# A decoder of six stages on one core: the causal and latent projections as products of 16-bit halves, and the narrow elements' projections in three items

## The chip, the core and the metric

The kernel runs on one core of one Trainium2 chip. The metric is the device time of one launch in microseconds (us). Three runs of the kernel before were timed; a fourth was recorded by the hardware profiler, and all rows below are of that one. The granted clock is the clock of TensorE (PE) that the chip allowed in a stretch; it has two levels here, full (2.4 GHz, shown as 1.00) and half (1.2 GHz, shown as 0.50).

## The reference, cut to what matters

`x` has the shape (4, 512, 128), `ctx` (4, 154, 128). Six stages follow one another, each as `x = layernorm(x + stage(x))`: windowed self attention (16 heads of 8), cross attention to `ctx` (16 heads of 8), a feed-forward with local attention and a routed heavy branch, block-causal attention (16 heads of 64), latent cross attention (16 heads of 64, whose keys are the 154 rows of `ctx` and the 512 rows of `x`), and a mixture of 8 experts. The change touches the projections of the first two and of the causal and the latent stage. Those last two compute:

```python
# causal
xn = (x - mean) / sqrt(var + EPS) * g + b
q, k, v = split(xn @ w_qkv, 3)                 # 128 -> 3 x 1024
dots = einsum('bhid,bhjd->bhij', q, k) * 64**-0.5
attn = softmax(where(frame_i >= frame_j, dots, -inf))
out = concat_heads(attn @ v) @ w_out + b_out
# latent
m, lat = layer_norm(ctx) * gm + bm, layer_norm(x) * gl + bl
q = lat @ Wq
k, v = split(concatenate([m, lat]) @ Wkv, 2)   # keys: 154 + 512
out = concat_heads(softmax(q k^T * 64**-0.5) @ v) @ Wout
```

## The kernel before

The program is one loop of two turns. A turn takes two batch elements (j = 0, 1) through all six stages. Within a turn every engine walks one common list of items, `order`, and does its own part of each item; the list is sorted by times that are written out by hand, so nothing is reordered at run time, and an engine that waits in one item holds up all its later ones.

In each turn of the profile the stages stand, from the span's start: loads and features to 19 us, the narrow stages (self and cross attention) to 216, the feed-forward to 420, the causal stage to 624, the latent stage to 1016, the experts to 1120. The second turn is the same.

**The narrow stages** go by windows of a nominal 12.0, one for each quad (four heads of an element). `beside_put(window, at, item)` places the items. In window n the quad's scores are made (`quad_score`, PE L978 to L990), the row maxima taken (DVE L1826, the "peaks"), and in window n+1 the maxima are turned (`crest`, PE L998, copied by ACT L1576), the scores made again transposed with the maxima subtracted (`dots`, PE L1016/L1020) and exponentiated (ACT L1595), then multiplied with the values (PE L1041). Ahead of an element's first quad stands its "prep", one item (L496 for self, L487 for cross): PE makes the q product (L923), the k product (L926) and the v products (L929, for cross L932 too). All of them take the one single-bank PSUM lane `misc` in turn (self j = 0 has a spare lane for k and v), so each product waits until the one before is taken out of the bank: q by DVE (L1785), which ACT then copies to 16 bits (L1559) and DVE subtracts from (L1787); k by ACT (L1563, L1564) with DVE's low half behind it (L1790); v by DVE (L1796).

**The causal and latent stages** go by "duos" (two heads), 16 to a stage and turn. `across_put` places their items. PSUM is a ring of three slots of two banks; beside it there are `misc` for the crests and a bank for sums. For duo n: `duo_project` multiplies the normalised tokens (`xn_t`, 32-bit) with q and k weights (32-bit; PE L1289, L1290, and L1287 for the 154 `ctx` rows), ACT writes the high 16-bit halves of q and k (L1514, L1515), DVE the low ones (L1869, L1871); `duo_score` (PE L1312, L1317) multiplies halves in three products (high·high, high·low, low·high), DVE takes maxima (L1881), POOL reduces them to two 16-bit halves (L2189, L2190), `duo_crest` (PE L1324) turns them and ACT copies (L1528); `duo_dots` makes the scores again transposed (PE L1337, L1342), ACT exponentiates (L1537); `duo_sum` multiplies with values (PE L1361); POOL adds up the exponentials (L2202 to L2217), the denominators are a product with ones (PE L1373, L1375), DVE takes their reciprocal (L1893) and POOL multiplies with it (L2224, the "settle"). The values come from `duo_value` items (PE L1299), two banks each, in the windows ahead of and within an element; those of causal j = 0 come earlier from the item "value" (PE L1069) at the end of the feed-forward. "normal" (ACT L1492 to L1501) scales the turned tokens out of PSUM into `xn_t` and `cn_t`.

The weights lie in two arenas, `w_a` and `w_b`, of which later stages reuse the columns.

```python
def duo_project(st, n, piece):
    ...
    banks = slot2("duo project", st, n, piece)
    if piece:
        pe.matmul(banks[0][:, 0:C], k_weight(st, p), cn_t[j][:, :], start=True, stop=True).then_inc(duo_projected, 1)
        return
    pe.matmul(banks[0][:, :], q_weight(st, p), xn_t[j][:, :], start=True, stop=True)
    pe.matmul(banks[1][:, :], k_weight(st, p), xn_t[j][:, :], start=True, stop=True).then_inc(duo_projected, 1)
```

Of the kernel before, what the change touches and what calls it, by code (L numbers as in the profile page):

```python
# [15 lines left out]
P = 128  # L16
T = S // P
J = 2
# [117 lines left out]
def decoder(nc, i, out):  # L136
# [9 lines left out]
    with ctx:  # L146
# [87 lines left out]
        w_ql5, w_kv5, w_o5 = part(w_a, 0, [1024]), part(w_a, 1024, [2048]), part(w_a, 3072, [8, D])  # L234
        w_s1, w_s3, w_s2 = part(w_a, 4096, [HID]), part(w_a, 4352, [HID]), part(w_a, 4608, [2, D])
        w_qkv4, w_o4 = part(w_b, 0, [3072]), part(w_b, 3072, [8, D])
# [58 lines left out]
        duo_least = sem("duo_least")  # L295
        duo_scored, duo_peaked, duo_split = sem("duo_scored"), sem("duo_peaked"), sem("duo_split")
# [166 lines left out]
        for n, (st, j, g) in enumerate(quads):  # L463
# [16 lines left out]
            if g == 3 and n < len(quads) - 1:  # L480
# [4 lines left out]
                if st is self_:  # L485
                    beside_put(n + 3, late + 1.4, "features", cross, j)
                    beside_put(n + 3, late + 3.4, "prep", cross, j)  # L487
# [100 lines left out]
        for st in (causal, latent):  # L588
            for j in range(J):
# [12 lines left out]
                if (st, j) != (causal, 0):  # L602
# [33 lines left out]
        def q_weight(st, p):  # L636
            p %= st.H // 2
            w = {"light": w_ql, "heavy": w_qh, "causal": w_qkv4, "latent": w_ql5}[st.name]
            return w[:, p * P:(p + 1) * P]

        def k_weight(st, p):
            p %= st.H // 2
            w = {"light": w_kvl, "heavy": w_kh, "causal": w_qkv4[:, 1024:2048], "latent": w_kv5}[st.name]
            return w[:, p * P:(p + 1) * P]

        def v_weight(st):
            return {"light": w_kvl[:, 512:1024], "heavy": w_vh, "causal": w_qkv4[:, 2048:3072],
                    "latent": w_kv5[:, 1024:2048]}[st.name]
# [36 lines left out]
        def store_free(eng, st, u):  # L685
# [6 lines left out]
            else:  # L692
# [3 lines left out]
                   "causal": 64 ** -0.5, "latent": 64 ** -0.5}  # L696
        OUT_BIAS = {"self": BP1, "cross": BO2}
# [86 lines left out]
        with nc.Fori(0, B // J) as turn_:  # L784
            with nc.Block() as block:
# [53 lines left out]
                def _(pe):  # L839
# [17 lines left out]

                    def features(st, j):
# [52 lines left out]
                    def narrow(st, j):  # L911
# [10 lines left out]
                        bk = fill(misc, (st.name, "q", j))  # L922
                        pe.matmul(bk[:, :], w[:, 0, :], x_t[j][:, :], start=True, stop=True).then_inc(misc.ready, 1)  # L923
                        ln = narrow_lane(st, j)
                        bk = fill(ln, (st.name, "k", j))
# [1376 lines left out]
```

## Time and profile before

| what | us |
|---|---|
| three timed runs, median (lowest to highest) | 2240.5 (2237.87 to 2257.58) |
| the profiled run, device time | 2245.67 |
| its span in the trace | 2244.1 |
| mean granted clock over the span | 0.936 |
| busy: PE / DVE / ACT / POOL | 1979.2 / 1290.1 / 885.0 / 855.2 |

The busy shares are means over stages with different limits; PE is busy for 88% of the span. A matmul with 32-bit operands is recorded twice (x2 in a row is one instruction of the program).

### The profile page before, as it was taken

The page shows a single profiled execution, that of the slowest core. Times are in us where ns is not written, and L with a number is a line of the kernel's source. Part 1 is how long each engine was busy: PE and PEld are TensorE (multiplying, and loading weights), DVE is VectorE, ACT ScalarE, POOL GpSimd, SP SyncE. Part 2 cuts the span into 40 slices and gives each one's busy share as a digit, 9 for nine tenths or more (in the row PEclk, how much of TensorE's full clock was granted, in tenths as well). Part 3 has the DMA queues.
Part 4 walks back from the last instruction along what each step waited for, and adds up shares of the span by engine and source line. Part 5 has one row for each costly group of instructions (what it writes and reads, how often), then busy time and mean ns, then how long its engine had stood idle before and what let it go on. Part 6 is the DMA issues. An engine that isn't in the chain of part 4 may idle for free. (4 is left out here: it accounts for less than half of the span.)

```text
span 2244.1 us, 33158 instructions
## 1 busy us (share of the span) xinstructions
PE 1979.2 (88%) x12808; PEld 850.8 (38%) x12808; DVE 1290.1 (57%) x2673; ACT 885.0 (39%) x1492; POOL 855.2 (38%) x1130
## 2 busy tenths in 40 slices
PE   7988767899999998979889877678999999989798
PEld 2332445444433332325523324454444333323255
DVE  5654784466666546525546547844666665465254
ACT  2654433243434433422135544332434344334221
POOL 3420321144446665650023203211444466657500
PEclk8999888899999999989969998889999999999899
DMA  3000000100001000000030000001000010000000
GB/s 113 1 1 1 1 1 1 45 1 1 1 1 57 1 1 1 1 1 1 7 116 1 1 1 1 1 1 45 1 1 1 1 57 1 1 1 1 1 1 10
DMA packets 24401, 27.03 MB, mean 12 GB/s; under 512 B 2885, under 2 KB 20398, under 8 KB 23726
## 3 DMA queue, kind: packets, MB, share of 16 engines
q1 hardware_dynamic: 24238, 24.83, 3.5%
q8 instruction: 106, 1.74, 0.3%
q14 instruction: 57, 0.47, 0.1%
HBM read 23.77 MB, written 1.05 MB: 11 GB/s over the span
## 5 line engine op out<-in xcount | busy, mean ns | idle before, releaser
L1881 DVE TENSOR_REDUCE peaks<-psum 128x2 f32<-128x1024 f32 (+3 forms) x320 | 308.1, 972 | 271.0 <-PE psum L1312 185.7
L1537 ACT ACTIVATE arena<-psum 128x1024 f32<-128x1024 f32 (+2 forms) x288 | 281.1, 976 | 286.8 <-PE psum L1342 286.7
L1361 PE MATMUL psum<-arena,v_arena 128*64 128x512 f32 (+4 forms) x1280 | 300.0, 556 | 0.4
L1893 DVE RECIPROCAL hx<-psum 128x512 f32<-128x512 f32 x64 | 214.9, 3357 | 112.2 <-PE psum L1375 112.2
L2212 POOL TENSOR_TENSOR arena<-arena 128x512 f32<-128x512 f32 x192 | 239.4, 1268 | 60.0 <-ACT arena L1537 55.4
L1337 PE MATMUL psum<-qk 64*128 64x512 f16 (+4 forms) x1920 | 233.7, 349 | 14.9 <-DVE qk L1867 6.8
L2224 POOL TENSOR_TENSOR o_arena<-o_arena,hx 128x512 f32<-128x512 f32 x64 | 81.3, 1271 | 391.2 <-DVE hx L1893 391.2
L1312 PE MATMUL psum<-qk 64*128 64x512 f16 (+4 forms) x2304 | 209.8, 301 | 8.9 <-DVE qk L1871 7.9
L1826 DVE TENSOR_REDUCE peaks<-psum 128x4 f32<-128x616 f32 (+2 forms) x160 | 149.6, 946 | 98.6 <-PE psum L983 44.7
L2173 POOL TENSOR_SCALAR arena<-arena,rden 128x128 f32<-128x128 f32 (+1 forms) x160 | 84.5, 528 | 312.2 <-DVE rden L1919 312.0
L2147 POOL TENSOR_TENSOR rstd<-ve,neg_half 128x4 f32<-128x4 f32 x40 | 40.7, 1018 | 358.3 <-DVE ve L1737 351.3
L1312 PEld LDWEIGHTS psum<-qk 64*128 64x128 f16 x2304 | 81.8, 94 | 160.1 <-issue 102.3
L1337 PEld LDWEIGHTS psum<-qk 64*128 64x128 f16 (+1 forms) x1920 | 70.2, 94 | 160.9 <-issue 59.9
L2157 POOL TENSOR_SCALAR_AFFINE_SELECT arena<-arena 128x256 f32<-128x256 f32 x192 | 73.1, 410 | 151.7 <-ACT arena L1595 150.4
L1629 ACT ACTIVATE arena<-psum,negmax 128x128 f32<-128x128 f32 (+1 forms) x160 | 62.0, 388 | 158.6 <-DVE negmax L1906 158.4
L1250 PE MATMUL psum<-x_t,w_b 128*128 128x512 f32 x256 | 115.8, 594 | 3.0 <-DVE arena L2059 3.0
L1361 PEld LDWEIGHTS psum<-arena,v_arena 128*64 128x64 f32 (+1 forms) x1280 | 66.4, 135 | 117.8 <-issue 106.9
L1660 ACT ACTIVATE arena<-psum 128x512 f32<-128x512 f32 x72 | 43.0, 597 | 136.7 <-PE psum L1250 131.4
L1595 ACT ACTIVATE arena<-psum 128x768 f32<-128x768 f32 (+1 forms) x96 | 82.8, 882 | 32.5 <-PE psum L1020 31.6
L1111 PE MATMUL psum<-qk 128*128 128x128 f32 (+1 forms) x320 | 81.4, 356 | 13.7 <-ACT arena L1629 12.2
L1514 ACT ACTIVATE qk<-psum 128x512 f16<-128x512 f32 x64 | 38.2, 597 | 136.3 <-PE psum L1290 136.3
L1906 DVE TENSOR_REDUCE negmax<-psum 128x1 f32<-128x128 f32 (+1 forms) x160 | 50.3, 315 | 72.4 <-PE psum L1111 68.0
(301 smaller groups left out, 3407.0 us busy)
## 6 DMA issues: line engine op xcount, KB each, us to landing
w_b<-in_w_e SPq DMA_DIRECT2D x4, 1024.0 KB, 7.0
w_b<-in_w_qkv SPq DMA_DIRECT2D x2, 1536.0 KB, 9.3
w_a<-in_w_kv SPq DMA_DIRECT2D x2, 1024.0 KB, 6.4
x_t<-in_x_t SPq DMA_DIRECT2D x4, 256.0 KB, 3.0
x<-in_x SPq DMA_DIRECT2D x4, 256.0 KB
w_a<-in_w_kvl SPq DMA_DIRECT2D x2, 512.0 KB, 4.5
w_b<-in_w_o SPq DMA_DIRECT2D x2, 512.0 KB, 10.5
w_a<-in_w_ql SPq DMA_DIRECT2D x2, 512.0 KB, 3.5
```

Source lines behind the costliest of these rows:

```text
L1111: mm = pe.matmul(s[:, 0:w], q[:, t * P:(t + 1) * P], keys[:, k0:k0 + w], start=True, stop=True)
L1250: pe.matmul(bk[:, :], w[:, c * P:(c + 1) * P], x_t[j][:, :], start=True, stop=True).then_inc(ln.ready, 1)
L1312: mm = pe.matmul(banks[h][:, c0:c0 + k1 - k0], q[own, a, t * P:(t + 1) * P], keys[own, b, k0:k1], start=(e == 0 and (a, b) == (0, 0)), sto ...
L1337: pe.matmul(banks[h][0:k1 - k * P, c0:c0 + q1 - q0], keys[own, a, k * P:k1], q[own, b, q0:q1], start=(e == 0 and (a, b) == (0, 0)), stop=T ...
L1361: mm = pe.matmul(sums_bank[64 * h:64 * h + 64, q0:q1], v_wide[0:rows_, k, P * p + 64 * h:P * p + 64 * h + 64], dense[n % 2][0:rows_, h, at ...
L1537: act.activation(dense[n % 2][0:rows_, :, c0:c1], psum[0:rows_, at:at + 2, 0:c1 - c0], ACT.Exp).then_inc(duo_exp, 1)
L1595: act.activation(dst, src, ACT.Exp).then_inc(dots_exp, 1)
L1826: dve.tensor_reduce(dst, src, AXX, ALU.max, negate=True).then_inc(quad_peaked, 1)
L1881: ins = dve.tensor_reduce(dst, src, AXX, ALU.max, negate=True)
L1893: dve.reciprocal(share[n % 2], bk[:, :]).then_inc(misc.free, 1)
L2173: pool.tensor_scalar(pr, pr, rden[:, ug % 2, t:t + 1], 1.0, ALU.mult, ALU.mult).then_inc(probs_ready.sem, 1)
L2212: ins = pool.tensor_tensor(t[:, h, :], t[:, h, :], e[:, h, item * S:(item + 1) * S], ALU.add)
```

## The change

1. **Causal and latent projections.** The weights of the two stages are loaded 512 columns further along their arena. Six new items "halve" to a stage turn them, 512 columns at a time, into 16-bit halves that are written behind: ACT writes the high half of 256 times the weight, DVE the low half (256·w − high) by a `scalar_tensor_tensor`; the item of chunk c waits for DVE to be done with chunk c−1, whose place it overwrites. Those of the causal stage stand in narrow windows 10 to 15 at 8.8, those of the latent stage in causal windows 8 to 13 at 10.0. "normal" now writes a 32-bit copy and a high half (ACT, two operations; four for latent, with the `ctx` rows), and DVE subtracts to get the low half (one operation; two for latent). `duo_project`, `duo_value` and the causal "value" item make each 32-bit product from three 16-bit ones (`halves_product`); PE waits for both sets of halves in the place of the loads and the normal. The copies out of PSUM carry the factor 1/256.
2. **Narrow projections.** "prep" is three items (0: q, 1: k, 2: v with the low half of k). For self j = 1 they stand in window 1 at 5.6, 8.6 and 11.2 instead of 1.3; for cross at 3.4, 5.9 and 8.4 after the same base instead of all at 3.4. For self j = 0 they stand together at the start as before.

SP's loads keep their order but for addresses; POOL's work is the same.

```diff
-        w_ql5, w_kv5, w_o5 = part(w_a, 0, [1024]), part(w_a, 1024, [2048]), part(w_a, 3072, [8, D])
+        w_ql5, w_kv5, w_o5 = part(w_a, 512, [1024]), part(w_a, 1536, [2048]), part(w_a, 3584, [8, D])
...
-            beside_put(j, 1.3, "prep", self_, j)
-        order = [("warm", self_), ("prep", self_, 0), ("lay", self_, 0, 0), ("lay", self_, 0, 1)]
+            for k, at in enumerate((5.6, 8.6, 11.2)):
+                beside_put(j, at, "prep", self_, j, k)
+        for c in range(6):
+            beside_put(10 + c, 8.8, "halve", causal, c)
+        order = [("warm", self_), *(("prep", self_, 0, k) for k in range(3)), ("lay", self_, 0, 0), ("lay", self_, 0, 1)]
...
+        for c in range(6):
+            across_put(8 + c, 10.0, "halve", latent, c)
...
+                    def halves_product(dst, a, b):
+
+                        for x_, y_ in HALVES:
+                            mm = pe.matmul(dst, a[:, x_, :], b[:, y_, :], start=(x_, y_) == (0, 0), stop=(x_, y_) == (1, 0))
+                        return mm
...
-            pe.matmul(banks[0][:, :], q_weight(st, p), xn_t[j][:, :], start=True, stop=True)
-            pe.matmul(banks[1][:, :], k_weight(st, p), xn_t[j][:, :], start=True, stop=True).then_inc(duo_projected, 1)
+            halves_product(banks[0][:, :], q_weight(st, p), xn_halves[j])
+            halves_product(banks[1][:, :], k_weight(st, p), xn_halves[j]).then_inc(duo_projected, 1)
...
+                    def halve(st, c):
+
+                        act.wait_ge(w_loaded[st.name], 16 * w_loads[st.name])
+                        n_w, _ = halved(st, 0, c)
+                        if n_w > 1:
+                            act.wait_ge(weights_halved, n_w - 1)
+                        act.activation(w_halves[st.name][:, c, 0, :], w_whole[st.name][:, c, :], ACT.Copy, scale=W_SCALE).then_inc(weights_high, 1)
...
+                    def halve(st, c):
+                        n_w, _ = halved(st, 0, c)
+                        dve.wait_ge(weights_high, n_w)
+                        dve.scalar_tensor_tensor(w_halves[st.name][:, c, 1, :], w_whole[st.name][:, c, :], W_SCALE, w_halves[st.name][:, c, 0, :], ALU.mult, ALU.subtract).then_inc(weights_halved, 1)
```

How the order of instructions moves is shown at three places.

ACT at the start of the second narrow window (self j = 1's prep; L1559/L1618 is the high half of q, L1563 and L1564/L1611 and L1612 take k out, L1576/L1630 copies the first quad's crest, L1572/L1626 is the lay of the next quads, L1595/L1649 the exponentials). Before:

```order
L1572 ACTIVATE o_arena<-psum 128x1024
L1559 ACTIVATE v_arena<-ho 128x512
L1563 ACTIVATE v_arena<-psum,cols 128x512
L1564 ACTIVATE ho<-psum,cols 128x512
L1576 ACTIVATE xs<-psum 128x512
L1572 ACTIVATE v_arena<-psum 128x1024
L1595 ACTIVATE arena<-psum 128x2x512 x2
L1595 ACTIVATE arena<-psum 128x2x384 x3
```

Now:

```order
L1626 ACTIVATE o_arena<-psum 128x1024
L1630 ACTIVATE xs<-psum 128x512
L1626 ACTIVATE v_arena<-psum 128x1024
L1649 ACTIVATE arena<-psum 128x2x512 x2
L1618 ACTIVATE v_arena<-ho 128x512
L1649 ACTIVATE arena<-psum 128x2x384 x2
L1611 ACTIVATE v_arena<-psum,cols 128x512
L1612 ACTIVATE ho<-psum,cols 128x512
L1649 ACTIVATE arena<-psum 128x2x384
L1626 ACTIVATE o_arena<-psum 128x1024
```

The three operations of the prep have moved from ahead of the crest to between the exponentials.

PE in a causal window, from a duo's first dots over the denominators of the duo before to the projection (L1289, L1290, now L883) and the next dots. Before:

```order
L1337 MATMUL psum<-qk 128x512 x6
L1342 MATMUL psum<-ho,arena 128x512 x2
L1373 MATMUL psum<-arena,ones_f 64x128 x2
L1375 MATMUL psum<-arena,ones_f 64x384 x2
L1289 MATMUL psum<-xn_t,w_b 128x512
L1290 MATMUL psum<-xn_t,w_b 128x512
L1337 MATMUL psum<-qk 128x384 x6
L1342 MATMUL psum<-ho,arena 128x384 x2
```

Now:

```order
L1372 MATMUL psum<-qk 128x512 x6
L1377 MATMUL psum<-ho,arena 128x512 x2
L1408 MATMUL psum<-arena,ones_f 64x128 x2
L1410 MATMUL psum<-arena,ones_f 64x384 x2
L883 MATMUL psum<-xn_t,w_b 128x512 x6
L1372 MATMUL psum<-qk 128x384 x6
L1377 MATMUL psum<-ho,arena 128x384 x2
```

The place of the projection is the same; two instructions became six.

DVE in one of the cross attention's windows, where a halving stands (L1841; L1773/L1846 is a copy for the routing, L1826/L1904 the row maxima, the two behind them split the maxima into halves). Before:

```order
L1773 COPY route<-psum 2x512
L1826 TENSOR_REDUCE peaks<-psum 128x2x2
L1831 CAST peaks_x<-peaks 128x16
L1832 TENSOR_TENSOR peaks_x<-peaks,peaks_x 128x16
L1826 TENSOR_REDUCE peaks<-psum 128x2x2 x2
```

Now:

```order
L1846 COPY route<-psum 2x512
L1841 SCALAR_TENSOR_TENSOR w_b<-w_b 128x512
L1904 TENSOR_REDUCE peaks<-psum 128x2x2
L1909 CAST peaks_x<-peaks 128x16
L1910 TENSOR_TENSOR peaks_x<-peaks,peaks_x 128x16
L1904 TENSOR_REDUCE peaks<-psum 128x2x2 x2
```

The halving stands ahead of the quad's last maxima.

## Rows read from the trace of the kernel before

**Rows 1.** Stretches: causal, latent. Start:end, length, busy PE, PEld, DVE, ACT, POOL, clock, DMA share, GB/s.
```profile
420.00:624.00 204.00, 196.85 (x1567) 83.31 (x1567) 135.97 (x175) 83.73 (x122) 86.03 (x96) 1.00 0.04 13
624.00:1016.00 392.00, 364.67 (x2286) 119.32 (x2285) 213.96 (x247) 152.39 (x198) 235.63 (x217) 0.97 0.03 9
```
**Rows 2.** Timeline, a causal window without values. Start, length, engine, line, operation, [idle before].
```profile
468.23 3.36 DVE L1893 RECIPROCAL hx<-psum 128x512 f32<-128x512 f32 x1 [1.10 <-PE psum L1375]
471.67 1.27 POOL L2224 TENSOR_TENSOR o_arena<-o_arena,hx 128x512 f32<-128x512 f32 x1 [5.61 <-DVE hx L1893]
...
475.88 0.24 POOL L2190 TENSOR_TENSOR peaks_x<-peaks,peaks_x 128x8 bf16<-128x8 f32 x1
...
476.17 0.40 PE L1324 MATMUL psum<-ident_bf,peaks_x 128*128 128x128 bf16 x4
...
479.29 1.13 PE L1289 MATMUL psum<-xn_t,w_b 128*128 128x512 f32 x2
...
479.48 3.36 DVE L1893 RECIPROCAL hx<-psum 128x512 f32<-128x512 f32 x1 [1.10 <-PE psum L1375]
...
480.26 1.02 PE L1290 MATMUL psum<-xn_t,w_b 128*128 128x512 f32 x2
```
**Rows 3.** Timeline, the reciprocals around a causal window with values.
```profile
490.73 3.36 DVE L1893 RECIPROCAL hx<-psum 128x512 f32<-128x512 f32 x1 [1.10 <-PE psum L1375]
...
503.63 3.36 DVE L1893 RECIPROCAL hx<-psum 128x512 f32<-128x512 f32 x1 [1.22 <-PE psum L1375]
```
**Rows 4.** Timeline, latent: a window without values, then one with them.
```profile
734.16 3.36 DVE L1893 RECIPROCAL hx<-psum 128x512 f32<-128x512 f32 x1 [1.00 <-PE psum L1375]
...
749.56 2.48 POOL L2217 TENSOR_TENSOR arena<-arena 26x512 f32<-26x512 f32 x2
...
752.42 1.08 PE L1375 MATMUL psum<-arena,ones_f 128*64 128x512 f32 x4
...
753.62 3.36 DVE L1893 RECIPROCAL hx<-psum 128x512 f32<-128x512 f32 x1 [1.00 <-PE psum L1375]
...
755.05 1.98 PE L1299 MATMUL psum<-w_a,xn_t 128*128 128x512 f32 x4
...
774.99 3.36 DVE L1893 RECIPROCAL hx<-psum 128x512 f32<-128x512 f32 x1 [1.00 <-PE psum L1375]
```
**Rows 5.** Timeline: six 16-bit products of 512 columns; the causal values in the feed-forward's end.
```profile
99.97 1.47 PE L909 MATMUL psum<-ones_of,ident_bf 128*128 128x512 bf16 x6
...
397.62 8.40 PE L1069 MATMUL psum<-w_b,xn_t 128*128 128x512 f32 x16
```
**Rows 6.** Timeline: the prep of self j = 1, the crests behind it, a cross prep.
```profile
31.67 1.13 PE L926 MATMUL psum<-x_t,w_a 128*128 128x512 f32 x2 [2.35 <-DVE ho L1785]
...
32.31 0.69 DVE L1787 TENSOR_TENSOR v_arena<-ho,v_arena 128x512 f16<-128x512 f32 x1 [0.69 <-ACT v_arena L1559]
...
34.15 2.08 PE L929 MATMUL psum<-w_a,x_t 128*128 128x128 f32 x8 [1.36 <-ACT ho L1564]
...
37.55 0.58 PE L998 MATMUL psum<-ident_bf,peaks_x 128*128 128x128 bf16 x4 [0.24 <-DVE v_arena L1796]
...
53.10 0.61 PE L998 MATMUL psum<-ident_bf,peaks_x 128*128 128x128 bf16 x4
...
63.11 0.40 PE L998 MATMUL psum<-ident_bf,peaks_x 128*128 128x128 bf16 x4
...
105.51 0.53 PE L926 MATMUL psum<-c_t,w_a 128*128 128x154 f32 x2 [0.85 <-DVE ho L1785]
```
**Rows 7.** Stretch, a narrow window behind that prep; columns as in rows 1.
```profile
44.00:56.00 12.00, 12.00 (x80) 3.04 (x80) 5.67 (x7) 4.34 (x6) 2.54 (x7) 0.56 0.01 1
```
**Rows 8.** Timeline: four DVE operations with POOL idle, and the same four beside POOL's adds.
```profile
100.33 1.11 DVE L1743 TENSOR_SCALAR x<-y,mv,rstd 128x128 f32<-128x128 f32 x4
...
679.74 5.10 POOL L2212 TENSOR_TENSOR arena<-arena 128x512 f32<-128x512 f32 x4 [0.59 <-ACT arena L1537]
680.80 4.12 DVE L1743 TENSOR_SCALAR x<-y,mv,rstd 128x128 f32<-128x128 f32 x4
```

More of the change, by code:

```diff
@@ L486, in decoder @@
                     beside_put(n + 3, late + 1.4, "features", cross, j)
-                    beside_put(n + 3, late + 3.4, "prep", cross, j)
+                    for k, at in enumerate((3.4, 5.9, 8.4)):
+                        beside_put(n + 3, late + at, "prep", cross, j, k)
                 elif j < J - 1:
@@ L1068, in value @@
                             bk = fill(ln, (st.name, "v", j, n))
-                            pe.matmul(bk[0:m, :], src, v_weight(st)[:, c:c + 512], start=True, stop=True).then_inc(ln.ready, 1)
+                            if st is causal:
+                                halves_ready(st, j)
+                                mm = halves_product(bk[0:m, :], xn_halves[j][:, :, k * P:(k + 1) * P], w_halves[st.name][:, 4 + c // 512, :, :])
+                            else:
+                                mm = pe.matmul(bk[0:m, :], src, v_weight(st)[:, c:c + 512], start=True, stop=True)
+                            mm.then_inc(ln.ready, 1)
                             use[st.name, "v", j, n % 2] = (ln, ln.filled)
@@ L1551, in gather, with narrow @@
                         keep(hot_qt[j])
-                    def narrow(st, j):
+                    def narrow(st, j, piece):
                         m = J * (st is cross) + j
                         n = S if st is self_ else C
-                        act.wait_ge(misc.free, misc.at[st.name, "q", j])
-                        if m:
-                            act.wait_ge(halves_made, 2 * m)
-                        act.activation(q_halves[m % 2][:, 0, :], q_full, ACT.Copy).then_inc(high_made, 1)
+                        if piece == 2:
+                            return
+                        if piece == 0:
+                            prep_high(st, j, m)
+                            return
                         ln = narrow_lane(st, j)
@@ L1564, in narrow, with prep_high @@
                         act.activation(k_full[:, 0:n], bk[:, 0:n], ACT.Identity, bias=bias).then_inc(ln.free, 1)
+                    def prep_high(st, j, m):
+                        act.wait_ge(misc.free, misc.at[st.name, "q", j])
+                        if m:
+                            act.wait_ge(halves_made, 2 * m)
+                        act.activation(q_halves[m % 2][:, 0, :], q_full, ACT.Copy).then_inc(high_made, 1)
                     def lay(st, n, side):
@@ L1607, in value @@
                             if n % 2 == 0:
-                                keep(v_store(st, j)[0:m, k, c:c + 512], ln=use[st.name, "v", j, 0][0], note=(st.name, "v", j, n))
+                                keep(v_store(st, j)[0:m, k, c:c + 512], scale=1.0 / W_SCALE if st is causal else 1.0, ln=use[st.name, "v", j, 0][0], note=(st.name, "v", j, n))
                     def project(st, p):
@@ L2104, in _ @@
                             value(st, *k)
+                        elif what == "normal":
+                            normal(st, *k)
+                        elif what == "halve":
+                            halve(st, *k)
                         elif what == "project":
```

128 lines of the change are left out of this document (83 added, 45 removed).

## Prediction, made before the changed kernel ran

> **What bounds the kernel now.** I read the stretches by stage first, then the timeline of single windows, then the rows of the preps. In the stages that the change touches most, PE is busy for 196.85 of 204 us (causal) and 364.67 of 392 us (latent), at a granted clock of 1.00 and 0.97 [rows 1]. That alone would say that every saved PE microsecond is a saved microsecond, but a mean over a stage hides that its windows have two kinds. A causal window without values lasts 479.48 − 468.23 = 11.25 us from one reciprocal to the next [rows 2], the next one 490.73 − 479.48 = 11.25 again [rows 2, 3], and one with a value pair 503.63 − 490.73 = 12.90 [rows 3]. In the first kind I see a closed loop: the denominators (L1375) release DVE's reciprocal (3.36 us), that releases POOL's settle (1.27), behind it POOL does its adds and splits the peaks (L2190, ends 476.12), and at 476.17 PE starts the crest (L1324), on which the dots and the next denominators hang [rows 2]. The projection at 479.29 stands behind the denominators and is not in this loop. So PE has work for nearly the whole 11.25, but the loop would hold that period alone. What is longer than the loop, 12.90 − 11.25 = 1.65 in a value window, is PE's own.
>
> Latent is alike: a window without values has 753.62 − 734.16 = 19.46, one with values 774.99 − 753.62 = 21.37. Its loop is shorter than the window by the pause between POOL's last add (749.56 + 2.48 = 752.04) and the denominators on PE (752.42), 0.38 us [rows 4]; of that I count 0.24 as to be had, as the next window's other ends are not all free.
>
> In the narrow stages the prep of self j = 1 stands out: PE stops 2.35 us ahead of k and 1.36 ahead of v [rows 6], and behind these stops the granted clock is low: 0.56 over 44 to 56 us, with PE busy for all of the 12.00 [rows 7]. The crests come at 37.55, 53.10 and 63.11: 15.55 for the first quad, 10.01 for the next [rows 6].
>
> **The change part by part,** per turn (a turn is half the run, and both are alike).
>
> *One product.* The 32-bit product of 512 columns takes 0.97 us in place (480.26 − 479.29) [rows 2], a value pair 1.98 [rows 4]. A 16-bit product of 512 columns takes 1.47/6 = 0.245, the first included [rows 5]; three are 0.65 to 0.74. Whether three with changing weights keep this pace isn't in these rows: the lower bound is no gain at all (0.97 against 0.97), the upper 0.97 − 0.65 = 0.32 each. I take 0.25, nearest to the 16-bit rows. A q and k pair then saves 0.5, a value pair 0.5, the `ctx` piece, with 154 of 512 columns, somewhat less: 0.17.
>
> *Causal.* Seven windows of the first kind gain nothing, as the loop covers the saving. Six windows with values gain 1.0 each (under the 1.65 that they stand above the loop): 6.0. Two windows with other PE work (end and normal items) gain 0.5 each: 1.0. At the start of the stage and in its last window nothing is beside PE: I estimate 1.2 each, the savings of a window and a bit: 2.4. Sum 9.4.
>
> *Latent.* Four windows without values: 0.24 each, 1.0. Eight with values 0.5 + 0.5 + 0.17 = 1.17, under the 1.91 that they stand above: 9.4. Two with values and a stall of their own I take at 0.9, two with the end items at 0.67 (no values): 3.1. Sum 13.5.
>
> *Causal values of j = 0.* Eight products take 8.40 us, 1.05 each [rows 5]. The copies out of two single banks hold them to some 0.75 to 0.85 each afterwards: 1.6, between 0 and 8 × 0.32 = 2.6.
>
> *Self j = 1's prep, set apart.* The stops of 2.35 + 1.36 = 3.7 go, if other products fill them. The first quad's interval becomes like the next: 15.55 − 10.01 = 5.5 less, if the clock stays up. The v products at the low clock (2.08 for 4 products, twice the full clock's) leave the path: 1.0. Sum 10. The projections still have to be made, now between dots; bounds are 3.7 (only the stops) and 13 (the q, k and v products quite hidden). What is late next is the pair of the quad's dots and DVE's maxima, which make up the 10.01.
>
> *The two cross preps.* A stop of 0.85 ahead of k [rows 6] and a like one ahead of v go; with a little of the clock I take 1.5 each, between 0.8 and 2.5: 3.
>
> *The new work.* A halving is one ACT copy and one DVE operation of 512 columns; the rows have the same form in the prep, 0.69 for DVE, which waited 0.69 for ACT [rows 6]. Twelve a turn: 12 × 1.38 = 16.6 if all of it were on the path, 0 if none. The ones in narrow windows stand ahead of the last maxima on DVE, and PE's crest waits for those; the maxima have some slack, so I charge 0.4 each for six: 2.5. Those in causal windows, with the longer normals, 1: ACT is busy for only 83.73 of 204 us there, DVE for 135.97 [rows 1]. If this cover is gone, 16.6 is the price of the halvings, and 6 subtractions of 0.69, 4.1, that of the normals. The low halves of k change their form, not their work; SP and POOL issue what they did.
>
> DVE's halving reads two operands from SBUF, as POOL's adds do. Four small DVE operations take 1.11 us with POOL idle and 4.12 beside POOL's adds, whose own pace stays 5.10/4 = 1.27 [rows 8]. So one that meets POOL waits up to about one add, and I keep 1.27 as the most that a halving or a subtraction can lose more than its 0.69. The Trainium skill, "SBUF — State Buffer", section "Who interferes with whom", says that a VectorE instruction with both inputs in SBUF contends with a GpSimd instruction that reads SBUF, because they share a pair of ports that whoever starts first locks for its whole instruction. The trace agrees for the four operations above in size (4.12 against 1.11). By that rule the 18 new DVE operations of a turn would each be held for one add in the stages where POOL adds: 18 × 1.27 = 23 per turn at most.
>
> *Sum.* 9.4 + 13.5 + 1.6 + 10 + 3 − 2.5 − 1 = 34 per turn, 68 for two. The profiled run took 2245.67 us, 0.2% over the median of the runs shown (2240.5). 2245.7 − 68 = 2177.7; I say 2177.
>
> **The rivals.**
>
> *The clock falls after the preps all the same* (the new items still make PE wait for DVE and ACT in the single bank `misc`, and the first quad's window is thin). For it: the low clock in rows 7 began with the short stops of the prep, and there will be stops at other places. Against: between the items there are now dots, which PE can do. Then the prep keeps the 3.7 of the stops, about 4 of 10, and the cross preps 1 of 3: 8 less per turn, 2177.7 + 16 = 2194.
>
> *Three products of halves save nothing over one of 32 bits* (each brings a weight load of its own, which isn't hidden). For it: three loads instead of two; a row of six of 0.245 has a single weight pattern. Against: the crest's four 16-bit products of 128 columns, each with a load of its own, take 0.40 [rows 2], and at the pace of rows 5 four times 128 columns would be 4 × 0.061 = 0.25 and a run-in, which leaves some 0.04 at most for a load. Then the wide stages' 24.5 go: 2177.7 + 49 = 2227.
>
> *PE bounds the bare windows too*, so that the loop shortens with PE. For it: PE is busy for 96% of causal [rows 1]. Against: the chain settle, adds, peaks, crest without a pause [rows 2]. Seven or eight causal windows by 0.5 and four latent ones by 0.43 more, 5.7 a turn: 2177.7 − 11.4 = 2166.
>
> *The halvings and subtractions land on the loops* (slower). The place is DVE's queue: what is behind such an operation, the maxima (about 1.2) that POOL's peaks and PE's crest wait for, comes late by the whole of it. The price is 0.69 + 0.69 + 1.27 = 2.65 and, for the halvings, 1.2 of maxima: 24 × 3.85 + 12 × 2.65 = 124 for both turns against a gross gain of 75: 2245.7 − 75 + 124 = 2295. It decides from 75/36 = 2.1 us per operation on, and is slower by over 1% from 2.6. Against: ACT and DVE have idle time in every window, and the latent halvings are ahead of need by several windows.
>
> **How the numbers follow.** The forecast (2177, own range 2160 to 2192) 0.56; clock falls (2194) 0.18; no gain in the products (2227) 0.10; bare windows gain too (2166) 0.08; halvings on the loops (2295) 0.04; a mixture that cancels within 1%: 0.04. About 1% is what a measurement of this kernel can tell from no change. Within the bounds of the prep (3.7 to 13), the product (0 to 0.32) and the new work (0 to 16.6) I set the range at 2148 to 2218: below 2148 all bounds would have to be good at once, and above 2218 lie the third case, the fifth and part of the mixture. Faster by over 1% (under 2218) are the first, second and fourth case and little else: 0.83. Within 1%: 0.12. Slower: 0.05.
>
> **What would show it.** In the profile after, causal windows without values should keep 11.2 us between reciprocals and those with values fall to 11.9; latent ones should be 19.2 and 20.2. Six records of halves in the place of L1289 and L1290 should take about 1.4 us. The first three crests should be about 10 to 12 apart, with a granted clock near 1.00 over 44 to 56 us. If bare causal windows shrink, the loop was wrong; if value windows don't, the products' price was; if crests in the cross windows come later than before by over 0.4 us, the halvings cost more than I charged.

## The result and the profile after

The changed kernel took 2214.12 us in the median of 4 runs (2212.16 to 2219.23), the kernel before beside it 2245.35 (4 runs). The ratio is 0.985, with a 95% interval of 0.9814 to 0.9886: faster by 1.5%, some 31 us. The forecast was 2177, a gain of 68 us and so over twice what came; the time lies in the range (2148 to 2218), the gain was mis-sized. The profiled run took 2214.82 us (span 2213.3, mean granted clock 0.936, as before).

Landmarks of the two traces show where it came from. The first is the second crest of the narrow stages, the others are the first maximum of the feed-forward, the first and the last reciprocal of the causal stage, the last of the latent stage, and the first weight load of the experts' last products (all times of starts, us):

| landmark | before, turn 1 / 2 | after, turn 1 / 2 | gain since the landmark above, turn 1 / 2 | forecast, a turn |
|---|---|---|---|---|
| second crest | 53.10 / 1172.68 | 47.60 / 1150.59 | 5.5 / 8.3 | 10 |
| feed-forward | 222.59 / 1342.13 | 219.37 / 1322.27 | −2.3 / −2.2 | 0.5 (cross preps 3, halvings −2.5) |
| causal, first | 445.40 / 1564.96 | 442.97 / 1545.45 | −0.8 / −0.4 | 2.8 (values 1.6, start 1.2) |
| causal, last | 638.34 / 1757.90 | 637.53 / 1740.03 | −1.6 / −1.6 | 7.2 (windows 8.2, new work −1) |
| latent, last | 999.26 / 2118.84 | 988.28 / 2090.74 | 10.2 / 10.2 | 13.5 with the row below |
| experts, last | 1111.55 / 2231.12 | 1097.78 / 2200.25 | 2.8 / 2.8 | |

(Turn 2's first gain is 22.09 less the 13.77 that turn 1 hands on.) The causal stage, forecast to give 7.2, took 1.6. The last two rows show 13.0 of the forecast 13.5, but 2.8 of this is not the change's. Behind the last latent reciprocal nothing was changed; the stretch from there to the experts' last products, with the columns of [rows 1], before and after:

```profile
999.26:1111.55 112.29, 104.17 (x432) 62.20 (x432) 54.80 (x146) 26.40 (x42) 3.29 (x3) 0.94 0.01 3
988.28:1097.78 109.50, 101.33 (x432) 61.28 (x433) 54.75 (x146) 26.41 (x42) 3.29 (x3) 0.96 0.01 3
```

The granted clock differs. In e2 and e3, which have the changed projections, the way from the last latent reciprocal to the very last product took 116.0 to 116.2 us as in the kernel before (116.2); in e10, which has none of the change, it took 113.2, as in the changed kernel's own trace (113.4).

The stretches, with the columns of [rows 1], causal and latent:

```profile
417.00:623.00 206.00, 189.43 (x1613) 80.26 (x1613) 144.37 (x185) 88.94 (x131) 88.11 (x96) 0.98 0.04 13
623.00:1004.00 381.00, 350.01 (x2353) 114.14 (x2351) 218.89 (x249) 153.62 (x200) 235.83 (x217) 0.96 0.03 9
```

PE's busy time fell by 7.4 us in the causal stage, whose length didn't fall: the saving became idle time. The timeline of a causal window without values and the one behind it with values answers to [rows 2, 3]:

```profile
476.86 1.47 PE L883 MATMUL psum<-xn_t,w_b 128*128 128x512 f16 x6
...
477.04 3.36 DVE L1974 RECIPROCAL hx<-psum 128x512 f32<-128x512 f32 x1 [1.10 <-PE psum L1410]
...
488.29 3.36 DVE L1974 RECIPROCAL hx<-psum 128x512 f32<-128x512 f32 x1 [1.10 <-PE psum L1410]
...
500.25 3.36 DVE L1974 RECIPROCAL hx<-psum 128x512 f32<-128x512 f32 x1 [1.22 <-PE psum L1410]
```

A q and k pair is now six records, 1.47 us in all. The window without values kept 488.29 − 477.04 = 11.25 us, the one with values fell from 12.90 to 11.96. The latent stage answers to [rows 4]:

```profile
732.75 3.36 DVE L1974 RECIPROCAL hx<-psum 128x512 f32<-128x512 f32 x1 [1.00 <-PE psum L1410]
...
751.97 3.36 DVE L1974 RECIPROCAL hx<-psum 128x512 f32<-128x512 f32 x1 [1.26 <-PE psum L1410]
...
772.18 3.36 DVE L1974 RECIPROCAL hx<-psum 128x512 f32<-128x512 f32 x1 [1.00 <-PE psum L1410]
```

The window took 19.22 without values (before 19.46) and 20.21 with them (before 21.37). The first two crests, the stretch of [rows 7] and the causal values of [rows 5]:

```profile
29.93 0.40 PE L1035 MATMUL psum<-ident_bf,peaks_x 128*128 128x128 bf16 x4 [0.65 <-DVE peaks_x L1910]
...
47.60 0.40 PE L1035 MATMUL psum<-ident_bf,peaks_x 128*128 128x128 bf16 x4
...
44.00:56.00 12.00, 11.78 (x114) 4.23 (x114) 9.15 (x25) 6.78 (x9) 5.42 (x14) 1.00 0.01 1
...
395.39 8.08 PE L883 MATMUL psum<-w_b,xn_t 128*128 128x512 f16 x24
```

The first crest is 7.6 us earlier (37.55 before), but the interval to the second grew from 15.55 to 17.67; the clock over 44 to 56 us is full where it was 0.56. The eight values take 8.08 instead of 8.40.

One causal window is out of line: from the denominators (L1410) of duo 9 to those of duo 10 it takes 573.88 − 555.84 = 18.04 us, where the kernel before took 13.17 (559.80 to 572.97). It is called window 10 from here, after the duo whose denominators end it, and the one ahead of it window 9; `across_put` numbers its windows otherwise and has most of it in its window 11. Its rows after:

```profile
553.10 1.27 POOL L2290 TENSOR_TENSOR arena<-arena 128x512 f32<-128x512 f32 x1
553.10 1.81 DVE L1841 SCALAR_TENSOR_TENSOR w_a<-w_a 128x512 f16<-128x512 f32 x1
...
555.84 0.81 PE L1410 MATMUL psum<-arena,ones_f 128*64 128x384 f32 x4
...
558.02 3.35 DVE L1974 RECIPROCAL hx<-psum 128x512 f32<-128x512 f32 x1
...
560.72 1.02 ACT L1584 ACTIVATE arena<-psum 128x1024 f32<-128x1024 f32 x1
561.28 4.08 DVE L1799 TENSOR_SCALAR xs<-x,mv,rstd 128x128 f32<-128x128 f32 x4
561.45 1.27 POOL L2309 TENSOR_TENSOR o_arena<-o_arena,hx 128x512 f32<-128x512 f32 x1 [3.11 <-DVE hx L1974]
...
562.67 1.81 POOL L2287 TENSOR_TENSOR arena<-arena 128x768 f32<-128x768 f32 x1
...
565.39 0.69 DVE L1950 SCALAR_TENSOR_TENSOR qk<-psum,qk 128x512 f16<-128x512 f32 x1
...
566.74 0.71 PE L1372 MATMUL psum<-qk 64*128 64x256 f16 x6 [4.08 <-DVE qk L1952]
...
573.88 0.82 PE L1410 MATMUL psum<-arena,ones_f 128*64 128x384 f32 x4
```

The same place in the kernel before:

```profile
564.00 2.03 DVE L1743 TENSOR_SCALAR xs<-x,mv,rstd 128x128 f32<-128x128 f32 x4
564.17 1.27 POOL L2224 TENSOR_TENSOR o_arena<-o_arena,hx 128x512 f32<-128x512 f32 x1 [3.60 <-DVE hx L1893]
...
566.37 1.81 POOL L2202 TENSOR_TENSOR arena<-arena 128x768 f32<-128x768 f32 x1 [0.93 <-ACT arena L1537]
```

Before, POOL waited 0.93 us for ACT's exponential between the settle and its adds. Of the four operations of the latent norm (item norm2, L1743 and now L1799) the second ended as the settle did, and the last two ran in this pause. After, the adds follow the settle at once, the third operation lasts until the first of them ends, and the four take 4.08 us instead of 2.03. Behind them on DVE come the low halves of the next duo (L1950, L1952), for which PE stands still for 4.08 us.

That is not the whole loss. The window up to PE's new start and from there on, before and after:

```profile
559.80:567.41 7.61, 7.41 (x44) 2.72 (x41) 7.18 (x9) 3.95 (x5) 3.08 (x3) 1.00 0.00 0
567.41:572.97 5.56, 5.51 (x60) 2.72 (x62) 3.06 (x4) 1.78 (x4) 3.15 (x5) 1.00 0.01 3
...
555.84:566.74 10.90, 6.63 (x48) 2.30 (x46) 10.80 (x19) 3.96 (x5) 4.78 (x4) 1.00 0.01 2
566.74:573.88 7.14, 7.09 (x61) 3.30 (x62) 4.45 (x5) 2.30 (x5) 1.66 (x3) 0.76 0.00 0
```

Of the 4.87 us, 3.29 come ahead of PE's new start. The other 1.58 come behind it, where the granted clock was 0.76 instead of full: it fell to half for 3.4 us just as PE took up work again.

### The profile page after: what moved, and what is told of

It is laid out like the page before. It is cut to its first block, busy times and chain, and to the rows that moved or that the text cites. A ratio compares the mean times of both kernels' runs of the same rounds, so it can differ in the third digit from the quotient of the medians.

```text
span 2213.3 us, 33758 instructions
## 1 busy us (share of the span) xinstructions
PE 1923.1 (87%) x13030; PEld 831.4 (38%) x13048; DVE 1322.5 (60%) x2709; ACT 903.5 (41%) x1528; POOL 862.4 (39%) x1130
## 3 DMA queue, kind: packets, MB, share of 16 engines
HBM read 23.77 MB, written 1.05 MB: 11 GB/s over the span
## 4 chain that ended last, share of the span: by engine, by line
PE 24%; DVE 9%; issue 8%; POOL 6%; ACT 3%; POOLq 0%; DVEq 0%; ACTq 0%
PE psum L1396 3%; PE psum L1372 2%; PE psum L883 2%; POOL arena L2297 2%; PE psum L1347 2%; PE psum L1292 1%; PE psum L1420 1%; DVE hx L1974 1%; PE psum L1078 1%; DVE route L2038 1%; PE psum L1410 1%; POOL arena L2302 1%; DVE peaks L1904 1%; PE psum L1229 1%; PE psum L1299 1%
## 5 line engine op out<-in xcount | busy, mean ns | idle before, releaser
L1974 DVE RECIPROCAL hx<-psum 128x512 f32<-128x512 f32 x64 | 214.9, 3357 | 113.4 <-PE psum L1410 113.4
L1347 PE MATMUL psum<-qk 64*128 64x512 f16 (+4 forms) x2304 | 211.3, 303 | 10.3 <-DVE qk L1952 8.2
L1904 DVE TENSOR_REDUCE peaks<-psum 128x4 f32<-128x616 f32 (+2 forms) x160 | 148.8, 946 | 76.1 <-PE psum L1027 37.1
L2232 POOL TENSOR_TENSOR rstd<-ve,neg_half 128x4 f32<-128x4 f32 x40 | 41.3, 1033 | 360.4 <-DVE ve L1793 353.4
L1649 ACT ACTIVATE arena<-psum 128x768 f32<-128x768 f32 (+1 forms) x96 | 82.7, 882 | 27.2 <-PE psum L1057 26.6
L1589 ACT ACTIVATE o_arena<-psum 128x512 f32<-128x512 f32 x64 | 38.2, 597 | 112.6 <-PE psum L1396 112.6
## 6 DMA issues: line engine op xcount, KB each, us to landing
w_b<-in_w_o SPq DMA_DIRECT2D x2, 512.0 KB, 10.9
```

The source lines that it names most:

```text
L1347: mm = pe.matmul(banks[h][:, c0:c0 + k1 - k0], q[own, a, t * P:(t + 1) * P], keys[own, b, k0:k1], start=(e == 0 and (a, b) == (0, 0)), sto ...
L1904: dve.tensor_reduce(dst, src, AXX, ALU.max, negate=True).then_inc(quad_peaked, 1)
L1974: dve.reciprocal(share[n % 2], bk[:, :]).then_inc(misc.free, 1)
```

## The experiments

Theories at the start. **C1**: window 10's loss has two causes, the halving in DVE's queue, by which the reciprocal comes late (558.02, where the denominators ended at 556.65), and PE's shorter products, by which the exponential comes early. Rivals: the halving alone (**C2**), PE's pace alone (**C3**). **N1**: the split of the narrow projections moves the prep's own work into the window and saves less than forecast. Rival **N2**: it saves what was forecast, and the halvings eat it. In the expectations VectorE is DVE, GpSimd POOL, ScalarE ACT, and the light stage is the feed-forward.

**e1, the split of the narrow projections alone**, on the kernel before (the three items as in the changed kernel, no halves; only the moved places are shown):

```diff
-            beside_put(j, 1.3, "prep", self_, j)
+            for k, at in enumerate((5.6, 8.6, 11.2)):
+                beside_put(j, at, "prep", self_, j, k)
...
-                    beside_put(n + 3, late + 3.4, "prep", cross, j)
+                    for k, at in enumerate((3.4, 5.9, 8.4)):
+                        beside_put(n + 3, late + at, "prep", cross, j, k)
```

> The kernel before with the narrow projections in three items, no halves anywhere. Theory N1 (the prep's own work, about 3 us of products and 4 us of VectorE, is only moved into the first window, so the split wins the stops and the clock but not the work): second crest 5 to 8 us earlier per turn, light stage's start 4 to 8 us earlier, total 8 to 16 us faster than before. Rival N2 (the split is worth the 13 us a turn of the prediction and the halvings of weights eat the rest): light stage's start 11 to 13 us earlier per turn, total 22 to 26 us faster.

2226.88 against 2246.6, ratio 0.9885 (0.9836 to 0.9934), 20 us, between N1's 8 to 16 and N2's 22 to 26. The trace is nearer N1: the second crest 5.5 us earlier in turn 1 and 6.5 in turn 2 (counted from turn 1's latent end), the feed-forward's start 4.9 and 10.2. The 10.2 lies above N1's 4 to 8.

**e2, the halves alone**: the changed kernel with the preps back together.

```diff
-            for k, at in enumerate((5.6, 8.6, 11.2)):
+            for k, at in enumerate((1.3, 1.301, 1.302)):
...
-                    for k, at in enumerate((3.4, 5.9, 8.4)):
+                    for k, at in enumerate((3.4, 3.401, 3.402)):
```

> The changed kernel with the narrow projections back together at their old times (1.3; 3.4), the halves of the causal and latent stage kept. N1: the other part of the gain, 31 less 8 to 16, so 15 to 23 us faster than before. N2: halvings cost 6 or more a turn in the narrow stages, so the light stage starts later than before by 5 us or more per turn and the total is 5 to 10 us faster than before. In both the causal window between the denominators of duos 9 and 10 should stay at 18.0 us and the latent windows with values at 20.2.

2243.24, ratio 0.9974 (0.9937 to 1.001): not told from no change, and less than either theory had (15 to 23 us, 5 to 10 us). With e1 that adds up to the whole change (0.9885 × 0.9974 = 0.986). Window 10 took 18.02, latent windows with values 20.2, as expected. From crest 9 (counted from 0) to the feed-forward the narrow stage lost 2.2 us a turn against before, not the 6 of N2. The whole gained less than its stages say, as its profile has the half clock for 353 us where the kernel before has 288: the mean over 31 to 56 us is 0.52, with the prep together again. Why it has more half clock elsewhere too stays open.

**e3, the latent halvings early.**

```diff
-            across_put(8 + c, 10.0, "halve", latent, c)
+            across_put(1 + c, 10.0, "halve", latent, c)
```

> The changed kernel with the six latent halvings in causal windows 1 to 6 instead of 8 to 13, so none stands in the window of the latent norm. Theory C1 (two causes: the halving holds VectorE's reciprocal up by 1.2 us, and PE's faster products bring GpSimd's adds forward, so that the four operations of the norm meet GpSimd's settle and adds without a pause): the window of duo 10 falls from 18.0 to 14 to 16.5 us, not all the way to 13.2. Rival C2 (the halving alone): 12 to 13.2. Rival C3 (PE's pace alone): stays at 17.5 or more.

2213.8, ratio 0.9825 (0.9778 to 0.9872). Window 10 (554.13 to 570.91) fell to 16.8, just outside C1's 14 to 16.5: C2 is out. Its rows:

```profile
555.06 3.36 DVE L1974 RECIPROCAL hx<-psum 128x512 f32<-128x512 f32 x1 [0.39 <-PE psum L1410]
...
558.33 4.11 DVE L1799 TENSOR_SCALAR xs<-x,mv,rstd 128x128 f32<-128x128 f32 x4
...
558.50 1.28 POOL L2309 TENSOR_TENSOR o_arena<-o_arena,hx 128x512 f32<-128x512 f32 x1 [3.59 <-DVE hx L1974]
...
558.66 1.02 ACT L1584 ACTIVATE arena<-psum 128x1024 f32<-128x1024 f32 x1
...
559.76 1.80 POOL L2287 TENSOR_TENSOR arena<-arena 128x768 f32<-128x768 f32 x1
```

The reciprocal is in time (the 1.2 us are back), yet the norm takes 4.11 all the same: the exponential ends at 559.68, a tenth before the settle does, and POOL has no pause. The clock fell here too: 0.76 over the 7.08 us behind PE's new start. The causal windows without values that now hold a halving grew to 11.6, and those that lost one fell to 11.24.

**e4, PE slowed down in this one window**: a product more, thrown away, for each product of halves in the value item and the projection there (only the helper is shown; its two callers in this window pass `more = 1`).

```diff
+                        for _ in range(more):
+                            pe.matmul(dst, a[:, 0, :], b[:, 0, :], start=True, stop=True)
```

> The changed kernel with one product more, thrown away, per product of halves in one causal window alone (the value item of element 1, second half, second pair, and the projection of duo 12), so that PE takes there about as long as with 32-bit products; the halving stays. C1: the window of duo 10 falls from 18.0 to 14 to 17 us although PE does more. C2: it stays at 18.0 or grows by up to 0.9. C3: 13 to 13.5.

One run, 2217.49. The window stayed at 18.00, which C1 had not expected and which by itself would speak for C2, which e3 rules out:

```profile
553.07 3.35 DVE L1977 RECIPROCAL hx<-psum 128x512 f32<-128x512 f32 x1
...
556.29 1.02 ACT L1587 ACTIVATE arena<-psum 128x1024 f32<-128x1024 f32 x1
556.33 4.07 DVE L1802 TENSOR_SCALAR xs<-x,mv,rstd 128x128 f32<-128x128 f32 x4
...
557.73 1.79 POOL L2290 TENSOR_TENSOR arena<-arena 128x768 f32<-128x768 f32 x1
```

The exponential came later within the window, but the reciprocal is late too (553.07, denominators to 551.71), and the pause is still closed. So C1 fell in its form, in which the two causes add up. In its place **C4**: either cause is enough to close the pause, and what costs is that the low halves stand behind the norm on DVE.

**e5, the norm behind the low halves and the maxima**: one number of the changed kernel.

```diff
-                        across_put(n - 5, 5.0, "norm2", st, j)
+                        across_put(n - 5, 7.3, "norm2", st, j)
```

> The changed kernel with one number changed: the normalisation of the latent tokens (item norm2, four operations of VectorE) at 7.3 of its window instead of 5.0, so behind the low halves of the next duo and the maxima; the halvings stay. Theory C4 (the 4.9 us of the window of duo 10 are the low halves that stand on VectorE behind the norm's four operations, and those stand behind GpSimd's settle and adds; a late reciprocal or early exponentials are each enough to close the pause of GpSimd in which they ran before): that window falls from 18.0 to 11.5 to 13.5 us, and the kernel gains 4 to 7 us a turn, 8 to 14 in all over the changed one. Rival C2 (the halving's delay of the reciprocal): it stays at 16 or more.

2196.31, ratio 0.9731 (0.9686 to 0.9776), clear of the changed kernel's interval. Window 10 fell to 12.59, at full clock:

```profile
564.17 0.63 DVE L1950 SCALAR_TENSOR_TENSOR qk<-psum,qk 128x512 f16<-128x512 f32 x1
...
564.71 0.68 DVE L1952 SCALAR_TENSOR_TENSOR qk<-psum,qk 128x512 f16<-128x512 f32 x1
...
566.73 2.06 DVE L1799 TENSOR_SCALAR xs<-x,mv,rstd 128x128 f32<-128x128 f32 x4
...
572.35 3.34 DVE L1974 RECIPROCAL hx<-psum 128x512 f32<-128x512 f32 x1
```

Its reciprocal ahead of that (560.90) is still late by the halving, and the low halves, which read PSUM, run beside the settle at 0.63 and 0.68. The median is 17.8 us under the changed kernel's, more than C4's 8 to 14: the causal stage gave 5.4 a turn, and two latent windows shortened too. The window of duo 18, in which the next latent norm stands, went from 21.27 to 20.20 at full clock in both, the same effect in small. That of duo 17 went from 25.29 to 23.71, but there the changed kernel has 3.4 us of half clock and e5 none; e3 and e6, with the norm in its old place, have 23.7 there too.

**e6, e3 and e4 at once.**

> The two edits of before at once: latent halvings in causal windows 1 to 6, and one thrown-away product more per product of halves in the one window. C4: each edit alone left the other cause standing (16.8 and 18.0), both together give the pause back and the window of duo 10 falls to 13 to 14 us. Rival C5 (something else holds it, for example the new form of the low half of k or the longer normals): it stays at 16 or more.

One run, 2204.28. The window is back at 13.18, which the kernel before had to 0.01 us, and the pause and the full clock with it:

```profile
560.69 2.03 DVE L1802 TENSOR_SCALAR xs<-x,mv,rstd 128x128 f32<-128x128 f32 x4
560.85 1.27 POOL L2312 TENSOR_TENSOR o_arena<-o_arena,hx 128x512 f32<-128x512 f32 x1 [3.59 <-DVE hx L1977]
...
562.98 1.80 POOL L2290 TENSOR_TENSOR arena<-arena 128x768 f32<-128x768 f32 x1 [0.86 <-ACT arena L1587]
```

PE does more work here than in e3 and the window is 3.6 us shorter, 2.1 of it ahead of PE's new start (9.70 to 7.62) and 1.5 behind it (7.08 to 5.56). So each cause was run alone (e3, e4), together with the other (the changed kernel) and with neither (e6), and only with neither did the pause open. C4 stands; C5 is out.

**e7, the narrow halvings a place later on DVE.**

```diff
-            beside_put(10 + c, 8.8, "halve", causal, c)
+            beside_put(11 + c, 0.3, "halve", causal, c)
```

> The changed kernel with the causal halvings at 0.3 of the next narrow window instead of 8.8, so on VectorE a place later, behind one more of the maxima or the split of the maxima. Theory N3 (a halving costs some 0.6 us a piece because it stands ahead of a quad's last maxima, which PE's crest waits for): the light stage starts 1.5 to 3 us earlier per turn than in the changed kernel at like clock, 3 to 6 in all. Rival N4 (it costs its time on VectorE or ScalarE wherever it stands in those windows): within 1 us per turn.

2209.58, ratio 0.9799 (0.9742 to 0.9855), not clear of the changed kernel's. From crest 9 to the feed-forward it gained 1.8 and 2.7 us in its two turns against before, where the changed kernel lost 0.7 and 1.6: 2.5 and 4.4 better. Most of that is the clock: behind crest 15, where no halving stands, the changed kernel's turn 1 took 14.13 us with 10.9 of half clock, e7 10.62 at full clock. At full clock in both, the interval from crest 9 to crest 10, which holds one halving, took 11.73 in the changed kernel (turn 1) and 11.14 in e7 (turn 2): 0.6 for a halving, as N3 says. What a halving does there in the changed kernel, in one timeline row and in the summary of DVE's line (minimum, median, maximum in ns; idle time and count):

```profile
160.05 0.69 DVE L1841 SCALAR_TENSOR_TENSOR w_b<-w_b 128x512 f16<-128x512 f32 x1 [2.29 <-ACT w_b L1548]
...
L1841 DVE SCALAR_TENSOR_TENSOR w_b<-w_b x12: 683/693/693, 150.7 to 1309.7; 128x512 f16<-128x512 f32 x12
L1841 DVE SCALAR_TENSOR_TENSOR w_a<-w_a x12: 691/945/1814, 518.6 to 1695.8; 128x512 f16<-128x512 f32 x12
...
  ACT w_b L1548: 13.9, 10
```

In the narrow windows the halving itself is always 0.69, but DVE stands before it until ACT has come to its half, 13.9 us in all before ten of the twelve; the maxima are behind it.

**e8, both moves, e5 and e7.**

> The norm later and the narrow halvings moved, together. C4 and N3: the sum of both, 11 to 20 us faster than the changed kernel, about 2195 to 2203. C4 with N4: 8 to 14 faster, as the norm's move alone. C2: 0 to 6.

2191.43, ratio 0.9711 (0.9668 to 0.9754): the best of all versions, faster than the kernel before by 2.9% and clear of the changed one. It is 22.7 us under the changed kernel's median, more than the 11 to 20 expected, and what made the rest isn't shown. Against e5 alone (0.9731) the second move isn't told apart.

**e9, the split of self alone**, on the kernel before: e1 with the three times of cross as 3.4, 3.401, 3.402.

> The kernel before with only the self projections of element 1 set apart; those of cross attention stay together, no halves. Theory N5 (the cross split is worth next to nothing, as its products and evictions move into windows that VectorE's maxima fill): total within 4 us of the run with both splits, so 14 to 22 us faster than before, and from crest 5 to crest 9 and from crest 9 to the light stage the same times as before within 1 us where the clock is alike. Rival N6 (it is worth the 3 us a turn of the prediction): 6 us less than with both, so 10 to 16 faster, if the self split gives 13 to 16.

2232.55, ratio 0.9918 (0.9878 to 0.9959), 17 us. It lies in N5's 14 to 22 and just above N6's 10 to 16, and the interval overlaps e1's, so the times don't settle it. The traces say more. From crest 5 to crest 9, a stretch with one cross prep, the kernel before took 48.07 at full clock and e1, with the split, 47.23 (its turn 2, also at full clock): 0.84 for the first cross prep. From crest 9 to crest 10, with the second, the kernel before took 12.82 and e7 12.13 (its turn 1), each with 3.4 us of half clock: some 0.7. So the split is worth about 1.5 a turn, between N5's next to nothing and N6's 3.

**e10, the norm's move on the kernel before.**

```diff
-                        across_put(n - 5, 5.0, "norm2", st, j)
+                        across_put(n - 5, 7.3, "norm2", st, j)
```

> The kernel before with the latent norm moved from 5.0 to 7.3 of its window, nothing else. C4 (the norm fitted into a pause of GpSimd in the kernel before, and the change closed that pause): the window of duo 10 changes little, 13.18 to between 12.3 and 13.2, and the whole gains at most 3 us a turn. Rival C6 (the norm's place was costly before too): that window falls to 11.5 or less and the whole gains 4 us a turn or more.

2248.17, ratio 0.9992 (0.9955 to 1.0028): no gain. Window 10, at full clock in both, went from 13.18 to 12.90. The norm's place cost next to nothing before the change; it is the change that made it dear, as C4 says and C6 denied.

## Why the prediction was right or wrong

**What held.** Causal windows without values stayed at 11.25 where no halving stands in them, and those with values and no norm came to 11.96, forecast 11.9: the loop is what it was taken for. The price of a product held: a pair of 32-bit products of 1.94 became 1.47 for six with the run-in, so the rival in which three halves save nothing is out, and with the bare windows unchanged so is the one in which PE bounds them. Latent windows came to 19.22 and 20.21, forecast 19.2 and 20.2. That the last two rows of the table sum to 13.0 of 13.5 is in part luck: with the experts' 2.8 off it is 10.2. At like clock, with e4, e6 and e9 for the windows in which it fell in one of the two traces, the latent stage gained 10.4. What is missing lies mainly in duo 18's window, which gained 0.14 (its norm, see e5), and in the stage's last two, which gained next to nothing.

**The step that failed most: "Six windows with values gain 1.0 each", with the causal stage's end.** Forecast 8.2 behind the stage's first reciprocal, less 1 for new work; measured −1.6. Four of the six gained 0.93 to 1.05. Window 9 gained nothing. It holds a layer norm, whose POOL operation stands between the settle and the adds and so lengthens the loop:

```profile
548.86 1.02 POOL L2232 TENSOR_TENSOR rstd<-ve,neg_half 128x4 f32<-128x4 f32 x1 [0.80 <-DVE ve L1793]
```

The 11.25 of the loop and these 1.82 us make 13.1, and the window took 13.4 before and after. This is read from the rows and was not tested; it says that a value window's excess over 11.25 need not be PE's own, as the prediction had it. Window 10 lost 4.9 to the closed pause and to the fall of the clock behind it (e3 to e6). Two windows without values that hold a halving grew by 0.35 (with the halvings, e3 moved this growth to other windows). The 1.2 us for the stage's end and the 0.5 each for the windows with end items, which no row carried, measured −0.1 to 0.2.

The mechanism in window 10 was priced on the wrong operations. The prediction bounded what the *new* DVE operations lose beside POOL's adds; those lost at most 1.1 (1.81 − 0.69). What it did not look at is which *old* DVE operations sit in POOL's pauses, and that a faster PE closes such a pause. The last rival had the place (DVE's queue) and the consequence (what is behind it comes late), but as a toll on each of 36 operations; it fell on one window a turn, and in small (1.1) on duo 18's. By its own numbers that rival is slower by 1% from 2.7 us an operation ((75 + 22)/36), not 2.6.

The Trainium skill, "SBUF — State Buffer", "Who interferes with whom", says that of two instructions that want the shared ports the one that issues first holds the other up for its whole length. The rows agree: L1841 and POOL's L2290 started together at 553.10, and the halving took 1.81 (0.69 alone); the four operations of the norm took 4.08 beside settle and adds and 2.03 with the pause. The four operations that the prediction set beside its rule for two SBUF inputs are such norms and have one tensor input each; the form with two is the halving's, 1.81 against 0.69.

**The self prep: mis-sized, and most of it by the clock.** Forecast 10, measured 5.5 and 8.3. "The first quad's interval becomes like the next" forgot that the prep's own products, evictions and copies now stand in that interval. At full clock it takes 44.14 − 29.93 = 14.2 us, not 10, as e6 shows:

```profile
29.93 0.40 PE L1037 MATMUL psum<-ident_bf,peaks_x 128*128 128x128 bf16 x4 [0.65 <-DVE peaks_x L1913]
...
44.14 0.40 PE L1037 MATMUL psum<-ident_bf,peaks_x 128*128 128x128 bf16 x4
...
30.00:44.00 14.00, 12.31 (x104) 4.50 (x104) 10.10 (x26) 9.04 (x12) 5.54 (x12) 1.00 0.39 142
```

Against this the first crest came 7.6 us earlier, more than the 3.7 + 1.0 of the sum. So at full clock turn 1 would have gained 7.6 + 15.55 − 14.21 = 9.0 (an estimate from the traces of both): two errors that nearly cancel. The 3.5 that are missing from it stand with the clock, which the sum had staying up. In turn 1 it still fell, for 10.3 us (31.0 to 41.3), where it had been 20.5 (34.0 to 54.5), and the interval took 17.67; in turn 2 it fell for 3.4 and the interval took 15.59. Part of the rival "the clock falls all the same" was true.

**Cross preps and narrow halvings.** Forecast +3 and −2.5; the stretch lost 2.3 and 2.2. At like clock the cross preps gave 0.84 and some 0.7 (e9), forecast 1.5 each, and one halving cost 0.6 (e7), forecast 0.4. The rest is the clock: in turn 1, 2.5 us were lost between crests 1 and 5 (45.15 to 46.41) and behind crest 15 (12.86 to 14.13). No cross prep and no halving stands there, and there was more half clock after than before (3.4 against 1.4 us, 10.9 against 6.8).

**Values and the causal start.** Forecast 2.8, measured −0.8 and −0.4. The first products of the 8.08 us ran at half clock (386.0 to 399.7 us), the later ones at the pace of the copies. The first duo's scores wait for DVE's low halves and not for PE: from its projection to its scores it took 4.84 us before (419.81 to 424.65) and 4.85 after (417.06 to 421.91). That the normal, now two ACT operations and a subtraction in the softmax's queues, was charged too little is argued and not shown. None of these was tested by itself. The stretch from the feed-forward's start to the first causal reciprocal also has more half clock after (77.9 and 75.1 us) than before (68.3), and e1, which has no halves, took 223.5 us at 75.1 and 222.3 at 68.3; so a loss of 0.4 or 0.8 is no larger than what the clock does there.

## What to carry to other kernels

A shorter instruction moves everything that was timed by it: before taking its saving, list the pauses of the other engines that its length made, and what runs in them. Where DVE and POOL hold each other up, as here, put DVE work that no one waits for behind the work that PE waits for; here one number in the order was worth 1.2% (0.985 to 0.973) where the whole change was worth 1.5. Compare a stretch before and after only where its granted clock is alike. And where work is moved out of a stall, count it again where it lands.

## What the runs showed of the hardware that was not expected

A tenth of a microsecond decided over 2 us of DVE time: with the exponential ending at 559.68 and the settle at 559.78 POOL left no pause and four operations took 4.11 us; with a pause of 0.86 us they took 2.03. Slowing PE down (e6 against e3) made the window 3.6 us shorter, 1.5 of it because the clock then stayed full.

The half clock differs between runs of like order by several microseconds a turn: the interval between the first two crests was 14.2, 15.6 or 17.7 us for the same instructions, by whether and how long the clock fell in it. The latent window of duo 17 took 23.7 us at full clock (e3, e5, e6) and 25.3 where the clock fell in it for 3.4 (the changed kernel, e2, e4). A saving of 1 or 2 us can't be read from one pair of traces where the clock differs. Stretches at full clock in both traces agree much better: from crest 5 to crest 9 it took 47.22 to 47.24 in six traces with the split.
